# NF4 codes transposed and then decoded on ScalarE by a chain of eight leaky relus, in place of two sums of relus decoded and then transposed

### Which function is being tuned?

```
NF4 = [-1.0, -0.6962, ..., 0.7230, 1.0]                  # 16 values
def dequant_nf4(codes, scales):                          # a scale for 64 codes of a row
    vals = NF4[codes].reshape(out_dim, in_dim // 64, 64)
    return (vals * scales[:, :, None]).reshape(out_dim, in_dim)
x = x + xattn(ctx, ctx, layernorm(x))
h = layernorm(x)
Wg, Wu = dequant_nf4(gate ...), dequant_nf4(up ...)      # [2752, 1024] each
Wd = dequant_nf4(down ...)                               # [1024, 2752]
x = x + (silu(h @ Wg.T) * (h @ Wu.T)) @ Wd.T
```

### What was edited?

A unit is now a whole block of one matrix, 1024 columns, 6 a chunk, one for two slots (`SLOTS` = 12); three are made before the first group. The raw codes are transposed first (one bf16 tile, 8 transposes) and decoded in the transposed layout: eight passes on ACT, each a leaky relu (`Prelu`) with its own scale, bias and slope, of the result of the one before, in place. DVE adds a constant and multiplies by the scale in one pass; ACT writes the high part straight to the weights' place, POOL the low part. In the transposed layout a scale belongs to 64 partitions and one column, so the scales are needed transposed: loaded at the start of the attention, transposed on DVE in blocks of 32 x 32 at its end, stored to DRAM by 20 DMAs whose landing the block waits for, and for each unit spread over the partitions by two DMAs from SP. The loops of all stages are written out.

```diff
-LOW = [(-0.09372339397668839, 0.6533904075622559), (-0.11047609895467758, 0.7263457775115967),
...
+BENDS = [(0.5529217870496214, -7.004340503185901, 0.6411044974528411),
...
-UNITS = 6 * CHUNK
+UNITS = 3 * CHUNK
-EARLY = 5
+EARLY = 3
+SLOTS = 2 * UNITS
...
 def unit(c, j):
+    which, ahead, buf = ((1, 1, 1), (2, 0, 0), (2, 1, 1), (0, 2, 0), (1, 2, 0), (0, 3, 1))[j]
+    n = CHUNK * c + ahead
...
 def attention(nc, x, ctx, weight, w_scale, codes_in, scales_in, scales_t, ctx_t, w8_t, X, xT, codes, ident, identb):
...
+            for which in range(2):
+                cols = slice(16 * which, 16 * which + 16)
+                sp.dma_start(gu_rows[:, 0:NB - 1, cols],
+                             scales_in[which][0:(NB - 1) * P, :].rearrange("(n p) s -> p n s", p=P)).then_inc(scale_in, 16)
...
-            with sp.Fori(0, B // 2 - 1) as i:
+            for i in range(0, B // 2 - 1):
...
+            sp.wait_ge(scale_turned, 3)
+            for q in range(4):
+                for which in range(2):
+                    rows = slice(32 * q + 16 * which, 32 * q + 16 * which + 16)
+                    whole = scales_t[which][:, 0:(NB - 1) * P].rearrange("s (n q j) -> s q n j", q=4, j=32)
+                    sp.dma_start(whole[:, q], gu_cols[rows, 0:NB - 1, :]).then_inc(scale_out, 16)
...
+            sp.wait_ge(scale_out, 16 * (4 * 2 + LAST // 32 * 2 + 4 * 2))
...
+            nc.vector.transpose(gu_cols[:, 0:NB - 1, :], gu_rows[:, 0:NB - 1, :]).then_inc(scale_turned, 1)
...
 def gated_ffn(nc, codes_in, scales_t, ctx_t, mask_t, X, xT, codes, x2_mv, identb):
...
         @block.sync
...
+            def next_spread(c, j):
+                if unit(c, j + 2) is not None:
+                    sp.wait_ge(scaled, number(c, j) + 1)
+                    sp.sem_inc(sp_held, 1)
+                    load_spread(c, j + 2)
...
 # POOL
+            def next_codes(c, j):
+                if unit(c, j + 2) is not None:
+                    pool.wait_ge(turned, number(c, j) + 1)
+                    pool.sem_inc(pool_held, 1)
+                    load_codes(pool, codes_in, code, code_in, c, j + 2)
...
 # ACT
+            def bend(c, j, ops):
+                level = y[pair_of(j)][0:a, 0:m]
+                for i in ops:
+                    scale, _, alpha = BENDS[i]
+                    if i == 0:
+                        act.wait_ge(turned, u + 1)
+                        if not (isinstance(u, int) and u < 2):
+                            act.wait_ge(low_made, u - 1)
+                        src = turn_ps[pair_of(j)][0:a, 0:m]
+                    else:
+                        act.wait_ge(bent, NBEND * u + i)
+                        src = level
+                    nc.scalar.activation(level, src, ACT.Prelu, bias=bias[0:a, i:i + 1], scale=scale, alpha=alpha).then_inc(bent, 1)
...
 # PE
-                pe.wait_ge(low_made, u + 3)
-                pe.wait_ge(placed, u + 1)
+                pe.wait_ge(code_in[slot], 16 * turn_count(c, j))
+                if not (isinstance(u, int) and u < 2):
+                    pe.wait_ge(bent, NBEND * (u - 2) + 1)
...
-                    pe.wait_ge(placed, number(c, b * GROUPS - 1) + 2)
+                    pe.wait_ge(low_made, UNITS * c + 2 * b + 2)
...
 # DVE
+                dve.wait_ge(bent, NBEND * number(c, j) + NBEND)
+                dve.wait_ge(spread_in[pair_of(j)], 32 * turn_count(c, j))
+                nc.vector.scalar_tensor_tensor(level, level, LEVEL, spread[pair_of(j)][0:a, 0:m], ALU.add,
+                                               ALU.mult).then_inc(scaled, 1)
```

More of the change, by code:

```diff
@@ L545, in sem @@
             return st.enter_context(nc.semaphore(name))
[L547 to L551, removed]
+        code, code_in = codes
+        y = [sb(f"b_level{i}", [P, D]) for i in range(2)]
+        spread = [sb(f"b_spread{i}", [P, D]) for i in range(2)]
+        bias = sb("b_bias", [P, NBEND])
         gu_w = [sb(f"b_gate_up{i}", [P, 2, 2, KT, P], BF16) for i in range(2)]
@@ L694, in _ @@
         def _(act):
[L695 to L700 removed]
+            def bend(c, j, ops):
+                if unit(c, j) is None:
                     return
[L702 removed]
+                a, m = used(c, j)
                 u = number(c, j)
[L704 to L715 removed]
@@ L740, in step @@
-            def step(c, j):
-                lines(c, j + 1, 2)
-                if unit(c, j) is not None:
-                    high(c, j)
-                lines(c, j + 1, 0)
-            act.wait_ge(bias_made, 1)
-            for first in (2, 0):
-                lines(-1, UNITS - EARLY, first)
-            for j in range(UNITS - EARLY, UNITS):
-                step(-1, j)
-                place(-1, j)
-            def chunk(c):
-                for s in range(UNITS):
-                    step(c, s)
+                level = y[pair_of(j)][0:a, 0:m]
@@ new lines, in high @@
+            def high(c, j):
+                act.wait_ge(scaled, number(c, j) + 1)
+                nc.scalar.activation(weights(c, j, 0), levels(c, j), ACT.Copy).then_inc(high_made, 1)
+            act.wait_ge(bias_made, 1)
+            first = UNITS - EARLY
+            bend(-1, first, range(NBEND))
+            bend(-1, first + 1, range(NBEND // 2))
+            high(-1, first)
+            bend(-1, first + 1, range(NBEND // 2, NBEND))
+            bend(-1, first + 2, range(NBEND // 2))
+            high(-1, first + 1)
@@ L757, in chunk @@
+            bend(-1, first + 2, range(NBEND // 2, NBEND))
+            def chunk(c):
+                for s in range(SLOTS):
+                    j = s // 2
+                    if s % 2 == 0:
+                        bend(c, j, range(0, 2))
+                        if unit(*before(c, j)) is not None:
+                            high(*before(c, j))
+                        bend(c, j, range(2, 4))
+                    else:
+                        bend(c, j, range(4, NBEND))
                     if s < CHUNK * GROUPS:
@@ L974, in _ @@
             clear()
+            for j in range(UNITS - EARLY, UNITS):
+                scale(-1, j)
             def chunk(c):
@@ L1117, in bodies @@
             body(1, 1)
-            with eng.Fori(1, B // 2 - 1) as i:
+            for i in range(1, B // 2 - 1):
                 body(2 * i, 0)
@@ L1460, in _ @@
                 store(b - 5)
-            with sp.Fori(B - 5, B) as b:
+            for b in range(B - 5, B):
                 store(b)
```

333 lines of the change are left out of this document (142 added, 191 removed).

### What did one profiled run look like?

One profiled execution on the slowest core, in us unless ns is written; L12 is line 12 of the kernel. 1 busy time (PEld: TensorE's weight loads), 2 busy tenths in 40 slices (PEclk: granted clock), 3 DMA queues, 4 the chain that ended last, 5 costly groups with the idle time before them and its releaser, 6 DMA issues. The chain is left out here.

```text
span 2000.6 us, 29937 instructions
## 1 busy us (share of the span) xinstructions
PE 1738.2 (87%) x8720; PEld 866.7 (43%) x8720; DVE 1822.7 (91%) x4424; ACT 1227.5 (61%) x1997; POOL 1083.1 (54%) x835
## 2 busy tenths in 40 slices
PE   6997199999999999999999999999999999442656
PEld 4665044444444444444444444444444443232322
DVE  4886799999999999999999999999999997796996
ACT  2443767566675666766766757667667561385754
POOL 2222756566565665655655656656566561254673
PEclk9999599999999999999999999999999999756778
DMA  8343111111110111111111111111011000221212
GB/s 310 116 137 86 21 22 21 20 22 21 19 25 15 23 21 19 25 19 19 21 20 20 23 21 19 25 15 25 19 21 23 17 13 2 85 63 53 64 42 84
DMA packets 96625, 81.88 MB, mean 41 GB/s; under 512 B 35216, under 2 KB 87184, under 8 KB 96528
## 3 DMA queue, kind: packets, MB, share of 16 engines
q1 hardware_dynamic: 60880, 63.99, 9.9%
q0 software_dynamic: 35648, 16.92, 7.1%
HBM read 74.72 MB, written 23.07 MB: 49 GB/s over the span
## 5 line engine op out<-in xcount | busy, mean ns | idle before, releaser
L713 ACT ACTIVATE b_high_line<-code,b_line_bias 128x512 f32<-128x512 bf16 (+2 forms) x528 | 348.6, 707 | 369.1 <-DVE b_weight L873 369.1
L814 PE MATMUL b_gate_ps<-xT_high,b_gate_up 128*128 128x512 bf16 x1408 | 440.6, 385 | 0.0
L814 PE MATMUL b_up_ps<-xT_high,b_gate_up 128*128 128x512 bf16 x1344 | 413.4, 379 | 0.0
L638 POOL TENSOR_TENSOR b_parts<-b_weight,b_parts 128x512 bf16<-128x512 f32 (+1 forms) x132 | 152.9, 1158 | 429.6 <-ACT b_parts L723 429.6
L713 ACT ACTIVATE b_low_line<-code,b_line_bias 128x512 f32<-128x512 bf16 (+2 forms) x528 | 347.4, 706 | 22.6 <-POOL b_high_line L655 20.9
L932 DVE MATCH_REPLACE8 b_left<-b_best,b_left 128x256 f32<-128x256 f32 x832 | 332.5, 403 | 0.0
L915 DVE MAX8 b_best<-b_left 128x8 f32<-128x256 f32 x832 | 308.2, 408 | 0.2
L814 PE MATMUL b_gate_ps<-xT_low,b_gate_up 128*128 128x512 bf16 x704 | 270.7, 384 | 0.0
L814 PE MATMUL b_up_ps<-xT_low,b_gate_up 128*128 128x512 bf16 x672 | 254.7, 379 | 0.0
L647 POOL TENSOR_TENSOR b_low_line<-b_low_line 128x512 f32<-128x512 f32 (+1 forms) x132 | 188.6, 1429 | 108.2 <-ACT b_low_line L713 107.7
L835 PE MATMUL b_down_ps<-b_down,b_inner_high 128*128 128x512 bf16 x704 | 226.6, 379 | 0.0
(11 more groups left out here) (155 smaller groups left out, 3129.1 us busy)
## 6 DMA issues: line engine op xcount, KB each, us to landing
x_rows<-in_x_dram SPq DMA_DIRECT2D x8, 1024.0 KB, 5.8
a_ctx<-in_ctx_dram SPq DMA_DIRECT2D x8, 1024.0 KB, 6.9
ctx_t<-a_kT SPq DMA_DIRECT2D x8, 1024.0 KB, 6.9
b_left<-ctx_t SPq DMA_DIRECT2D x64, 128.0 KB, 2.1
mask<-mask_t SPq DMA_DIRECT2D x16, 512.0 KB, 3.9
out_dram<-x_rows SPq DMA_DIRECT2D x8, 1024.0 KB, 4.0
code<-in_L_ffn_gate_codes_dram POOLq DMA_DIRECT2D x42, 128.0 KB, 3.0
code<-in_L_ffn_up_codes_dram POOLq DMA_DIRECT2D x42, 128.0 KB, 2.8
```

The lines of the kernel that those rows point to most:

```text
L638: nc.gpsimd.tensor_tensor(parts[j % 2][0:a, 1, 0:n], weight[j % 2][0:a, 0:n], parts[j % 2][0:a, 0, 0:n], ALU.subtract).then_inc(low_made, 1)
L713: ins = nc.scalar.activation((low_line, high_line)[side][i][0:a, 0:n], code[slot][0:a, 0:n], ACT.Relu, bias=line_bias[0:a, side, i:i + 1], ...
L814: ins = nc.tensor.matmul(out, gu_w[b][:, which, wp, k, 0:rows], xT[xp][:, k, tg * HW:(tg + 1) * HW], start=(k == 0 and n == 0), stop=(k == ...
```

### What were the times without the change?

| | us |
|---|---|
| median of 3 runs (lowest, highest) | 2000.94 (2000.66, 2002.02) |
| the profiled execution's own span | 2000.6 |
| attention, to DVE's last act | 0 to 200.6 |
| feed-forward layer on PE, first to last matmul | 247.4 to 1714.6 |
| pooling, fp8 layer | 1718.7 to 2000.6 |
| PE, DVE, ACT, POOL busy | 87%, 91%, 61%, 54% |

### What was predicted before the run?

The prediction took TensorE to set the pace. Its terms, -29.9 - 49 - 2.6 + 5 - 2 = -78.5 us from 2000.6, gave 1922 us, with a range of 1903 to 1958.

### Did it help?

Change in run time: -3.9%.

The changed kernel takes **1923.75 us** (median of 4 runs, 1922.13 to 1926.04) against 2001.48 for the kernel before in the same session (2000.66 to 2003.20): a ratio of 0.9614, 95% interval 0.9600 to 0.9627. The forecast was 1922, with a range of 1903 to 1958. The profiled execution spans 1920.4 us, 80.2 less than before's 2000.6.

What follows compares the result with a forecast made beforehand.

Steps and rivals of the forecast that it cites:

- turns: TensorE's transposes of weights in the layer, 0.46 us per eight: 28.5 us in place of 58.4, so -29.9 us.
- waits of turns: TensorE's waits in the layer for GpSimd's low part of the weight before transposing: all 49 us gone.
- ends of the layer: TensorE's other 13 us lost at the layer's start and last chunk: taken to stay, 0 us gained.
- boundary and start: Attention's end to the layer's first matmul: +14.0 us for transposing and storing scales, but a shorter start; together -2.6 us.
- early loads of scales: Six loads ahead of the weight and x loads on SP's queue early in the attention: +5 us (0 to +8).
- loops in the attention: Writing out the attention's six looped bodies removes issue gaps in TensorE's weight loads: -2 us (0 to -6).
- Its 91% was never the path: VectorE's busy share in the kernel before: claimed not to set the pace, so relieving it gains nothing by itself.
- PE sets the pace: In the layer before, TensorE was claimed to bound each chunk: 129.8 us without waits, 5.3 lost per looped chunk.
- The rival of a slower chain: Dependent in-place bends on ScalarE become the pace: gain used up at 2.3 us a bend, about 2110 at 2.5; chance 0.05.
- GpSimd and SP's queue: In the layer, GpSimd's low parts have over a slot to spare and SP's spread loads delay nothing: cost 0.
- PE goes on waiting: Rival: a late split, load or product keeps TensorE's 5.3 us of waits in ten chunks: 1975 us; chance 0.10.
- slow stores: Rival: the twenty stores between attention and layer go one after another, 42 us in place of 12: 1952 us; chance 0.11.

Runs made afterwards that it cites:

- both edits: The kernel before with every run-time loop written out and VectorE's decoding subtract and add on 64 of 512 columns: 1945.70 us, ratio 0.9720.
- late loads: The changed kernel with the six loads of scales moved from the head of SP's queue to its third attention body: 1916.11 us, ratio 0.9570.
- the written-out kernels before: The kernel before with every run-time loop written out, alone (1971.85 us) or also with VectorE's decoding subtract and add on 64 of 512 columns (1945.70 us).
- narrow joins: The kernel before, loops left in, with VectorE's decoding subtract and add on 64 of 512 columns: 1955.44 us in one run.
- 12 bends: The changed kernel with four bends that change no value added to each unit's eight on ScalarE: 1943.87 us in one run.

### Why was the prediction right, and where it was not?

The time came out 1.75 us from the forecast, and the terms mostly held. That it came so close is luck in part: terms that came out worse by 6.4 us in all met others that came out better by 8.1 (profiled executions).

| term | forecast | measured | from |
|---|---|---|---|
| turns | -29.9 | about -29 | chunks of 129.7 and 127.0, 10.7 chunks |
| waits of turns | -49 | -50.4 | layer of before, and with both edits |
| ends of the layer | 0 | -4 | what is left of 33.1 |
| boundary and start | -2.6 | +0.8 | stage table |
| early loads of scales | +5 | +7.1 | late loads; +5.5 by the written-out kernels before |
| loops in the attention | -2 | -2.9 | late loads, against before; -1.3 by the written-out kernels before |
| later stages | 0 | -1.8 | stage table; no cause found |
| sum | -78.5 | -80.2 | |

*Turns* held. The row's 0.46 was right for the eight transposes (0.44 more when done twice). With a matmul taken at 0.2137 a turn takes 0.66 in all, and before, 10.81 - 48 x 0.2137 = 0.55; 127 x 0.55 - 62 x 0.66 = 29.

*Waits of turns* came out in the sum, which had been read from the distance of the chunks; the waits that carry a name make only 32.6 of the 49. The sentence about VectorE did not hold: "Its 91% was never the path, and is no gain by itself". With less work on VectorE and nothing else changed the kernel gained 47 us. VectorE was busy for 130.0 us in a chunk, 9 of them by passes drawn out under GpSimd's, and TensorE for 129.7: both set the pace, and whatever delayed VectorE, such as 2.2 us at a turn of the loop and 1.4 behind a table load, delayed the chunk. By the same sum the 29.9 us of the turns were to be had only together with VectorE's relief; with 130 us left there, a chunk could not have come down to 127. That is argued and was not run. I concluded that "PE sets the pace" from the distance of matmuls within a group, where TensorE runs at its own speed under either reading. The sum of VectorE's busy time over a chunk would have told the two apart. The rule that bears on it is in the Trainium skill, Perfetto Trace Analysis, Identifying the Most-Contended Engine: the engine with the highest occupancy is to be optimized first, and TensorE is judged by other measures than its busy share. By that rule 91% pointed to VectorE, and the narrow joins agree with it.

*ScalarE*: a bend was taken at 1.2 us and takes 1.145 on average (1.18 in the start's chain: 8.23 for seven). The rival of a slower chain fell with that; 12 bends cost 0.5 us a chunk and a wait of 5.7 at the end, and did not make ScalarE the pace. That each bend waits for the one before adds 0.03 us. The Trainium skill, ScalarE: Activation LUTs, What ACT_TABLE_LOAD costs, gives 280 ns and 0.833 a column for an activation with a bias from a tile, 1.133 us here as an estimate by that page: the trace's 1.145 agrees.

*GpSimd and SP's queue* were costed at nothing, and behind the first matmul TensorE waits for neither. That GpSimd's passes draw out VectorE's was not in the prediction, and ScalarE's table loads were counted on ScalarE alone.

*Boundary and start* was too low by 3.4. The boundary alone held: 14.0 forecast, 14.7 gained when it was hidden. The stores took 12.2 us to issue where 9.9 was taken, while SP went on to the next block 1.7 us after the last of them, against 2.5. The start failed on a step that I did not look at: in SP's queue the search's first tiles stand behind the first spread loads, the scale pass stands behind the first search rounds on VectorE, and ScalarE's high part behind the scale pass. That is 3.6 us by its experiment, beside a stop of 3.50.

*Early loads*: too low by up to 2, since one of them held the queue for 11.39 us, far from the 1.62 of the row it was priced by. *PE goes on waiting* and *slow stores* did not come: no wait is left in a chunk, and the stores overlap. Of the signs named, chunks of 127.0, bends 1.18 apart, ScalarE at 54% (430 of 800 us) and VectorE at 73% came as forecast; the first matmul came at 252.5 in place of 248. (For the lower end of its own range the prediction's terms give 1910, not 1908.)

### What carries over to other kernels?

Where two engines are both above 85%, add up each one's busy time for one pass of the loop before naming the bound: if the sums agree, any small delay on either costs time, and relief of one brings the pass down to the other's sum and no further (here from 135.1 to 130.7 us, and to 129.7 without the loop). Compare passes of one size as well: the time by which some are longer than the rest need not be the engine's own work. What an overhead is worth (here a turn of a run-time loop and the table loads that go with it) depends on the spare time of the engine that pays it: 30 us in the layer on a full VectorE, 8 with some room, nothing at 73%. A move that brings loads or stores to another stage should be placed where queues are idle; 28 us lay in the order at the front alone, three moves and the order of the bends together.

### What was not expected of the hardware?

A turn of the run-time loop left VectorE 2.4 us without work with the old body (narrow joins) and 2.8 with the new, and TensorE no wait that carries the loop's name. The kernels with the layer's loop have 18 table loads of 1.28 us on ScalarE in the layer, two for each pass of the loop; those with it written out have one. The Trainium skill, Advanced Engine Details and Errata, Control Flow Timing, gives about 108 ns for a compare-and-branch; the 2.4 and 2.8 us are over twenty times that, and what fills the rest no run here shows.

In the kernel before, VectorE's decoding passes over 512 columns took 0.69 us at most where no GpSimd pass overlapped them, and up to 1.66 where one did (L861, L868, L873); passes that read one tile from PSUM (L999, L1006) stayed at 0.69 under such an overlap. Why, no run here shows.

After the wait of 19.7 us at the layer's start TensorE's matmuls start 0.427 us apart (three of them from 252.46 to 253.74) at a granted clock of 0.73 from 252 to 262, which mixes the lower of its levels, 1.2 GHz, with the upper; from 257.55 on they start 0.2137 apart, and the clock is 1.00 from 262. With 12 bends, where TensorE waited 5.7 us in the last chunk, the granted clock was 1.00 ahead of the wait (1590 to 1596) and 0.63 in the stretch behind it, by the windows:

```profile
1602.70:1608.00 5.30, 5.30 (x16) 2.04 (x17) 4.44 (x9) 2.63 (x4) 3.23 (x2) 0.63 0.04 12
```

A load of scales in runs of 64 bytes held SP's queue for 11.39 us when it followed another of its kind at the very start, where the same line took 1.44 us the second time, and the last two loads together 1.21. Moved to the third body, at 42 us, it held the queue for 5.63.
